# Moving a layer norm and a router out of the gap between two stages, and fetching router weights through device memory

## What was changed

- Centre, square, variance and router logits of the third norm are done for blocks 0 to 2 inside the second attention, some pairs after each block is complete; the root, the inverse and the routing chain for these three blocks follow at the last two pairs (`route 1`). Block 3 has its norm and a second routing chain of its own (`route 2`, 4 columns in place of 16) in units 0 to 11; the chain steps stand between the low halves of units 8 to 11.
- The weights are turned to 8 rows, stored to a tensor in device memory, and read back per unit with one row broadcast to 128 partitions, into a ring of six buffers. The selector matmuls and the ScalarE copies are gone. The second bias is a per-partition scalar, so the matmuls for its sum are gone too.
- `down` results go round three PSUM banks in place of two; `weigh` runs two to three units behind. The last unit is added directly in the final step.

```diff
@@ last_norm_tensor, last_norm_scalar, last_norm_vector: removed, with their calls
@@ route_tensor, route_vector, route_scalar: take n of
+        ROUTES = ((0, slice(0, TR)), (1, slice(0, TR - TC)), (1, slice(TR - TC, TR)))
@@ def weights_vector(dve, layer, c):
             dve.wait_ge(wT_raw, n)
+            if layer == 1:
+                dve.tensor_copy(wT1[:, chunk(c)], turned_weights(layer, c)[0:E, 0:TQ]).then_inc(w_turned, 1)
+                return
@@ second_attention_sync
             sp.wait_ge(ln_done, NQ - 1)
+            sp.dma_start(b2T[:, :], b2_1.rearrange("e d -> d e"), allow_slow_non_contiguous=True).then_inc(b2_in, 16)
...
+            def load_weights(k):
+                c, e = divmod(k, E)
+                if k >= WRING:
+                    sp.wait_ge(y_mul, k - WRING + 1)
+                sp.dma_start(weights[k % WRING], w_rows[e, chunk(c)].partition_broadcast(P)).then_inc(weights_in[k % WRING], 16)
...
+            store_weights(0)
+            sp.wait_ge(w_stored, 16)
+            for k in range(WRING):
+                load_weights(k)
+            store_weights(1)
+            store_weights(2)
+            sp.wait_ge(w_stored, 48)
+            for k in range(WRING, UNITS1):
+                if k == E * (NQ - 1):
+                    store_weights(NQ - 1)
+                    sp.wait_ge(w_stored, 16 * NQ)
+                load_weights(k)
...
@@ second_attention_scalar, pair
+                if p > TC and p % TC == 1:
+                    square(act, 3, p // TC - 1)
+                if left == 1:
+                    root(act, 3, 0, NQ - 1)
@@ second_attention_vector, pair
+                if p > TC and p % TC == 1:
+                    copy_centred(dve, 3, p // TC - 1)
...
+                if left == 1:
+                    invert_std(dve, 3, 0, NQ - 1)
...
+            def beside_route(step):
+                if step == 1:
+                    move_probabilities(NP2 - 1)
+                if step == 2:
+                    update(NP2 - 2)
+                if step == 4:
+                    scale(dve, 3, 0)
+                if step == 6:
+                    low_x(dve, 0)
+                if step == 7:
+                    normalize(NP2 - 1)
+                if step == 9:
+                    update(NP2 - 1)
+                if step in (11, 13, 15, 18):
+                    low(dve, 0, (11, 13, 15, 18).index(step))
+                if step == 17:
+                    copy_centred(dve, 3, NQ - 1)
+            for p in range(NP2 - 1):
+                pair(p, p % RING, p // RING, min(2, NP2 - 1 - p), first=p == 0)
+            route_vector(dve, 1, beside_route)
@@ second_attention_tensor, pair
+                if p > TC and p % TC == 2:
+                    route_tensor(pe, 1, p // TC - 1)
...
+                    if c == 0 and left == 0:
+                        pe.wait_ge(route_step, ROUTE_STEPS + 1)
+                    if c == CT and left == 0:
+                        pe.wait_ge(updated2, p)
+                        spread_scale(pe, 3, 0)
...
+                if p > 0 and p % TC == 0:
+                    centre(pe, 3, p // TC - 1)
+                if p > TC and p % TC == 1:
+                    pe.wait_ge(updated2, p)
+                    variance(pe, 3, p // TC - 1)
@@ mixture1_tensor
         def y1_bank(k):
-            return (ps_o if k % 2 else ps_m)[:, 0:TQ]
+            return (ps_t[:, 1, :], ps_m[:, :], ps_o[:, :])[k % 3][:, 0:TQ]
...
-            def spread(k):
-            def base(c):
...
+            up(0, 0)
+            up(0, 1)
+            turn_output(NP2 - 1)
+            up(0, 2)
+            up(0, 3)
+            centre(pe, 3, NQ - 1)
+            for k in range(1, UNITS1):
                 for f in range(FK):
                     up(k, f)
+                    if k == 1 and f == 1:
+                        variance(pe, 3, NQ - 1)
+                    if k == 2 and f == 0:
+                        weights_tensor(pe, 1, 0)
+                    if k in (3, 4) and f == 1:
+                        weights_tensor(pe, 1, k - 2)
+                    if k == 5 and f == 1:
+                        spread_scale(pe, 3, 1)
+                    if k == 7 and f == 1:
+                        route_tensor(pe, 1, NQ - 1)
+                    if k == 13 and f == 1:
+                        spread_scale(pe, 3, 2)
+                    if k == 17 and f == 1:
+                        spread_scale(pe, 3, NQ - 1)
+                    if k == 21 and f == 1:
+                        weights_tensor(pe, 1, NQ - 1)
+                    down(k - 1, f)
@@ mixture1_vector
+            def weigh(k):
+                c, e = divmod(k, E)
                 dve.wait_ge(y_done, k + 1)
+                dve.wait_ge(weights_in[k % WRING], 16 * (k // WRING + 1))
...
+                dve.scalar_tensor_tensor(out=total if e == 0 else prod, in0=y1_bank(k), scalar=b2T[:, e:e + 1], in1=weights[k % WRING],
+                                         op0=ALU.add, op1=ALU.mult).then_inc(y_mul, 1)
+                if 0 < e and k < LAST:
+                    dve.tensor_tensor(total, total, prod, ALU.add).then_inc(y_add, 1)
...
+            def beside_route(step):
+                k, f = 8 + (step - 1) // 5, (step - 1) % 5
+                if f < FK:
+                    low(dve, k, f)
+                else:
+                    behind(k)
```

More of the change, by code:

```diff
@@ L67 @@
 RING = 4
+WRING = 6
 HALF = 64
@@ L184, in flamingo @@
         whole = kst_f[:, 2 * FK * TQ:3 * FK * TQ].rearrange("p (f n) -> p f n", f=FK)
-        work = kst_f[:, 3 * FK * TQ:3 * FK * TQ + 4 * TQ].rearrange("p (s n) -> p s n", n=TQ)
-        x_halves = hl[:, :, :]
+        prod = kst_f[:, 3 * FK * TQ:3 * FK * TQ + TQ]
+        total = kst_f[:, 3 * FK * TQ + TQ:3 * FK * TQ + 2 * TQ]
+        x_halves = kv[:, :, :].rearrange("p a n -> p (a n)")[:, 0:T].bitcast(F16).rearrange("p (h t) -> p h t", h=2)
+        wT1 = sc_flat[0:E, 2 * S2:2 * S2 + T]
+        weights = [sc_flat[:, TQ * i:TQ * (i + 1)] for i in range(WRING)]
+        b2T = sb("b2T", [P, E])
         q2 = qbd_f[:, 4 * TR * E:4 * TR * E + 4 * HALF].bitcast(F16).rearrange("p (r h u n) -> p r h u n", r=2, h=2, u=2)
@@ L290, in flamingo @@
         w_low = sem("w_low")
[L291 to L294, removed]
+        w_turned = sem("w_turned")
+        w_stored = sem("w_stored")
+        weights_in = [sem(f"weights_in{i}") for i in range(WRING)]
+        b2_in = sem("b2_in")
         y_done = sem("y_done")
@@ L542, in weights_vector, with route_scalar, route_vector @@
                               ALU.subtract).then_inc(w_low, 1)
[L544 to L549, removed]
+        def route_scalar(act, n):
+            act.wait_ge(route_step, ROUTE_STEPS * n + ROUTE_EXP)
+            act.activation(rm[:, 3, ROUTES[n][1]], rm[:, 2, ROUTES[n][1]], ACT.Exp).then_inc(route_exp, 1)
+        def route_vector(dve, n, between):
+            layer, own = ROUTES[n]
+            count = own.stop - own.start
+            step = [ROUTE_STEPS * n]
+            a, b, c, d = (v[:, own, :] for v in rt)
+            m = [rm[:, i, own] for i in range(4)]
             def link(instruction):
@@ L571, in route_vector @@
[L571 to L586, removed]
@@ new lines, in one_hot @@
+                link(dve.tensor_reduce(m[1], dst, axis=AX.X, op=ALU.max))
+                link(dve.tensor_tensor(dst, dst, per_token(m[1]), ALU.is_equal))
+            dve.wait_ge(logits, (NQ, 2 * NQ - 1, 2 * NQ)[n])
+            dve.wait_ge(ln_inv, (NQ, 3 * NQ - 1, 3 * NQ)[n])
+            link(dve.tensor_tensor(a, logits_bank(n).rearrange("p (i e) -> p i e", e=E), per_token(std[0:RT, 1, own]), ALU.mult))
+            link(dve.tensor_tensor(a, a, rb_sb[0:RT, layer, :].unsqueeze(1).broadcast_to([RT, count, E]), ALU.add))
@@ new lines, in route_vector @@
+            one_hot(b, a, 0)
+            link(dve.scalar_tensor_tensor(out=c, in0=b, scalar=-3.0e38, in1=a, op0=ALU.mult, op1=ALU.add))
+            one_hot(d, c, 2)
+            link(dve.tensor_tensor(m[2], m[2], m[0], ALU.subtract))
+            assert step[0] == ROUTE_STEPS * n + ROUTE_EXP
+            dve.wait_ge(route_exp, n + 1)
+            link(dve.tensor_scalar(m[0], m[3], 1.0, None, ALU.add))
+            link(dve.reciprocal(m[1], m[0]))
+            link(dve.tensor_tensor(m[2], m[3], m[1], ALU.mult))
@@ L592, in flamingo @@
+            link(dve.tensor_tensor(b, b, per_token(m[1]), ALU.mult))
+            link(dve.tensor_tensor(d, d, per_token(m[2]), ALU.mult))
+            assert step[0] == ROUTE_STEPS * (n + 1)
+            dve.tensor_tensor(c, b, d, ALU.add).then_inc(routed, 1)
         PAIRS = E // 2
@@ L813, in second_attention_sync @@
                              x_out[:, TC * c:TC * (c + 1), :]).then_inc(stored, 16)
+            store_weights(0)
[10 more added lines that the diff above has]
+                load_weights(k)
+                if k % E == 2 and k > 2 * E:
+                    store_out(k // E - 2)
+            for c in range(2, NQ):
+                store_out(c)
```

(182 more changed lines are left out.)

142 lines of the change are left out of this document (58 added, 84 removed).

## What the kernel has to compute

```python
x = x + tanh(g_xattn[1]) * softmax(layernorm(x) @ ctx.T * scale) @ ctx      # 32 batches of 56 queries, 1500 keys, D = 128
n = layernorm(x)                                                            # 1792 tokens
logits = n @ W_router + b_router                                            # 8 experts
w = softmax over the two largest logits, 0 for the others
for e in range(8):
    h = relu(n @ W1[e] + b1[e])                                             # 512 hidden
    out += w[:, e] * (h @ W2[e] + b2[e])
x = x + tanh(g_ffn[1]) * out
```

## Where the time went without the edit

| what | value |
|---|---|
| median of three runs | 1144.69 us (1140.53 to 1146.36) |
| the profiled execution | 1145.49 us, span 1143.7 us |
| PE busy | 1085.7 us, 95% |
| VectorE busy | 787.8 us, 69% |
| ScalarE busy | 782.6 us, 68% |
| chain that ended last | PE 89%, SP queue 3%, VectorE 2%, ScalarE 2% |
| second attention, one pair (880.32 to 897.51 us holds two) | PE busy 17.19 of 17.19 us, DMA share 1.04 |
| mixture, steady (1048 to 1086 us) | PE busy 38.00, ScalarE 37.60, VectorE 30.85 of 38.00 us |

### Profiler output for the unedited kernel

One profiled execution on the slowest core, in us unless ns is written; L12 is line 12 of the kernel. 1 busy time (PEld: TensorE's weight loads), 2 busy tenths in 40 slices (PEclk: granted clock), 3 DMA queues, 4 the chain that ended last, 5 costly groups with the idle time before them and its releaser, 6 DMA issues.

```text
span 1143.7 us, 33972 instructions
## 1 busy us (share of the span) xinstructions
PE 1085.7 (95%) x13334; PEld 886.7 (78%) x13334; DVE 787.8 (69%) x2169; ACT 782.6 (68%) x1417; POOL 651.0 (57%) x635
## 2 busy tenths in 40 slices
PE   4579999999999999999999999999899999899997
PEld 3479989989899899899998998784678878445554
DVE  6547777777777777777777776736666663688886
ACT  5447767767677777776776766544455653899997
POOL 3578888888888888888888887617411100000000
PEclk9989999999999999999999999989999998999999
DMA  8754454444544445345345343249189990000000
GB/s 216 216 169 131 137 146 119 132 146 123 130 141 134 121 138 146 115 133 158 107 132 161 104 130 120 65 137 185 56 191 233 217 173 1 1 1 9 9 1 17
DMA packets 162079, 137.28 MB, mean 120 GB/s; under 512 B 35920, under 2 KB 137712, under 8 KB 161920
## 3 DMA queue, kind: packets, MB, share of 16 engines
q1 hardware_dynamic: 160912, 129.73, 43.6%
q10 hardware_dynamic: 1008, 5.38, 1.5%
HBM read 68.98 MB, written 8.03 MB: 67 GB/s over the span
## 4 chain that ended last, share of the span: by engine, by line
PE 89%; SPq 3%; DVE 2%; ACT 2%; DMA 1%; issue 1%; POOL 1%; DVEq 0%; ACTq 0%
PE ps_t L1694 25%; PE ps_o L1709 14%; PE ps_s L1684 14%; PE ps_s L1001 4%; PE ps_o L974 4%; PE ps_m L1652 3%; PE ps_m L1013 3%; PE ps_o L1013 3%; PE ps_t L755 3%; PE ps_s L933 3%; PE ps_t L955 2%; PE ps_m L1727 2%; SPq L379 2%; PE ps_t L1001 1%; PE ps_o L1718 1%
## 5 line engine op out<-in xcount | busy, mean ns | idle before, releaser
L1550 DVE CUSTOM_DVE_ANT_0 sc<-ps_s,bias_sb 128x500 f32<-128x500 f32 x672 | 442.0, 674 | 195.6 <-PE ps_s L1684 191.5
L1425 ACT ACTIVATE ptT<-ps_t 125x512 f32<-125x512 f32 x672 | 380.7, 611 | 199.8 <-PE ps_t L1694 191.7
L1694 PEld LDWEIGHTS ps_t<-id_sb,sc 128*125 128x125 f32 x2688 | 401.9, 189 | 23.5 <-issue 0.6
L1291 POOL TENSOR_SCALAR sc<-sc,negmax 128x1500 f32<-128x1500 f32 x224 | 339.7, 1516 | 122.1 <-DVE negmax L1558 118.4
L1694 PE MATMUL ps_t<-id_sb,sc 128*125 128x128 f32 x2688 | 405.6, 273 | 0.0
L1684 PE MATMUL ps_s<-kst,qbd 120*128 120x500 f16 x672 | 257.6, 385 | 14.7 <-POOL qbd L1274 8.8
L1709 PE MATMUL ps_o<-ptT,vp 125*32 125x112 f32 x6144 | 174.2, 262 | 0.4 <-issue 0.4
L1709 PEld LDWEIGHTS ps_o<-ptT,vp 125*32 125x32 f32 x6144 | 143.8, 110 | 15.7 <-issue 0.8
L1274 POOL TENSOR_TENSOR qbd<-qs,window_sb 120x280 f16<-120x280 f16 x160 | 100.6, 655 | 7.0 <-DMA qs<-q_hl 7.0
L1116 DVE TENSOR_TENSOR kst<-kst 128x448 f16<-128x448 f32 x128 | 77.6, 622 | 31.4 <-ACT kst L1094 30.7
L1684 PEld LDWEIGHTS ps_s<-kst,qbd 120*128 120x128 f16 x672 | 67.3, 100 | 40.4 <-POOL qbd L1274 15.9
(11 more groups left out here) (225 smaller groups left out, 1475.5 us busy)
## 6 DMA issues: line engine op xcount, KB each, us to landing
kst<-kT SPq DMA_DIRECT2D x240, 118.1 KB
kst<-hl SPq DMA_DIRECT2D x240, 118.1 KB
kv<-in_ctx_dram SPq DMA_DIRECT2D x24, 672.0 KB
kvx<-in_ctx_dram SPq DMA_DIRECT2D x12, 672.0 KB
kst<-in_ctx_dram SPq DMA_DIRECT2D x12, 672.0 KB
k_kept<-kT SPq DMA_DIRECT2D x8, 756.0 KB, 5.2
ptT<-k_kept SPq DMA_DIRECT2D x8, 756.0 KB, 8.5
normed<-in_ctx_dram SPq DMA_DIRECT2D x8, 672.0 KB
```

Source lines behind the costliest of these rows:

```text
L1291: pool.tensor_scalar(sc[:, s, :], sc[:, s, :], negmax[:, s:s + 1], 1.0, ALU.add, ALU.mult).then_inc(shifted, 1)
L1425: act.activation(turned(t, q), ps_t[0:KP, q, :].rearrange("p (c r) -> p c r", r=P), ACT.Exp).then_inc(probs, 1)
L1550: dve.tensor_tensor_reduce(out=sc[:, s, KT * j:KT * (j + 1)], in0=ps_s[:, j, 0:KT], in1=bias_sb[:, t, KT * j:KT * (j + 1)], scale=SCALE0, ...
L1694: last = pe.transpose(ps_t[0:KP, q, P * c:P * (c + 1)], sc[:, slot(n), KP * cc:KP * (cc + 1)], id_sb[:, :])
```

## A guess before measuring

The prediction took TensorE, busy 38.00 of 38.00 us in steady mixture units, as the limit. Its terms, 16.6 + 7.4 + 0.6 - 12.2 + 3 - 2, gave about 13 us gained: 1131 us forecast, between 1122 and 1141.

## Measured

Change in run time: -1.0%.

The changed kernel takes 1131.68 us, median of four runs (1131.17 to 1132.91), beside 1144.93 us for the kernel before: a ratio of 0.9896, interval 0.988 to 0.9913. Timed a second time on another chip it took 1131.81 us beside 1143.85 us: 0.9906, interval 0.987 to 0.9943. The profiled execution took 1131.65 us, its span is 1129.8 us against 1143.7 us before.

What follows compares the result with a forecast made beforehand.

Steps and rivals of the forecast that it cites:

- The gap of 18.1 us shrinks to 1.5 us: Between last attention matmul and first `up`: first block's `x` halves made under the last pair's matmuls, so 16.6 us go.
- The norm's matmuls are moved into full stretches, and paid again: Third norm's TensorE work, moved into stretches TensorE already fills: 3.3 us per block, four times 13.3, of which 12.2 new.
- The selector matmuls cost a slot of 0.186 us each: In the mixture units: 32 selector matmuls and 8 bias sums go, each taking a 0.186 us slot, 7.4 us gained.
- Start-up waits halve, 3 us: First 39 us of the mixture, TensorE idle 6.2 us beside the routing chain: waits stay at about half, 3 us gained.
- The second routing chain and the table switches cost 2 us: Second chain loads VectorE in units 8 to 11; the root's extra table switch falls in an attention pair: 2 us lost.
- The last add goes, 0.6 us: The last add goes, gaining about 0.6 us.
- The strongest way to slower, the trip of the weights through device memory, 20 us: First `weigh` held until banks fill; routing stalls last pair and units 8 to 11: 20 us; slower by over 0.5%: 0.05.

## Looking back

### Why the prediction was right

The forecast was 1131 us and the kernel took 1131.7 us, 13.3 us less than before. The main cause is the one forecast: the third layer norm and the routing chain of three blocks left the gap between the second attention and the mixture. With these put back behind the last pair, and all else as changed, the kernel took 1140.2 us: 8.5 us of the gain (9.5 us by the stages of the two profiles). That the sum came within a microsecond is partly luck, since errors of opposite sign met: a drain of 3.9 us was not foreseen and the tail grew where it was to shrink, while a loss of 2 us did not come, and 1 to 4 us of the timed gain lie outside the terms.

- *The gap of 18.1 us shrinks to 1.5 us.* Right. From the last transpose of the last pair to the first `up` it was 21.1 and 19.4 us in two profiles of the kernel before, and 4.7 us in both of the changed kernel: 14.7 to 16.4 us less. Between the forecast's own marks, the end of the last attention matmul and the first `up`, it was 18.1 and 16.3 us, and 0.2 us in the changed kernel: 16.1 to 17.9 us less, for 16.6 forecast; one spread of the scales, 1.1 us, now lies just ahead of these marks. Much of the old gap was not waiting but work at a low clock. The kernel before, the gap (us, busy us of TensorE first, granted clock behind the instruction counts):

```profile
953.00:971.00 18.00, 17.03 (x98) 15.35 (x99) 5.61 (x12) 4.30 (x7) 0.00 (x0) 0.72 0.00 1
```

  The router logits of one block took 0.79 us there at full clock, and 1.50 us from 960 us on, at 0.50. The same small matmuls are cheaper between large ones, at full clock.
- *The norm's matmuls are moved into full stretches, and paid again.* Right. On a stretch of the attention at full clock the change added 8.1 us, and with the moved matmuls of three blocks issued twice, some 6.5 us by their slots, it took 6.9 us more again. The context loads, at a DMA share near 1, hide none of it. A wait of over 1 us for a transfer shows in one profile alone, of the kernel before, arriving at 808.9 and not 814.9 us (1.3 us). It is not shown that the early arrival brings this: with the norm put back the attention began at 808.0 us and shows no such wait.
- *The selector matmuls cost a slot of 0.186 us each.* Right. With one more matmul of that size per unit the units took 5.8 us more for 32 than in the kernel with the moved matmuls issued twice, both at full clock in the units; 4.3 us as timed, against a changed kernel whose clock falls there. ScalarE, busy 37.60 of 38.00 us before, was not the limit.
- *Start-up waits halve, 3 us.* About right in size, but not by halving the waits: in the first 39 us of the units TensorE's idle time went from 6.2 to 4.5 us, and its granted clock from 0.96 to 1.00, which by an estimate (0.04 of 39 us) is worth another 1.6 us, so 3.3 us. (With the norm put back the units took 167.1 us, with it moved 162.0 us; but that kernel starts worse than the kernel before, at a clock of 0.90, so the 5.1 us between are not this term.)
- *The second routing chain and the table switches cost 2 us.* They cost nothing that shows, so this term of the forecast failed. In units 8 to 11 TensorE is busy 20.00 of 20.00 us (1002 to 1022 us). The table switches stand under matmuls, here on ScalarE's timeline in the last but one pair:

```profile
945.93 1.28 ACT L482 ACT_TABLE_LOAD   x1 [1.25 <-PE ps_m L466]
947.23 0.27 ACT L482 ACTIVATE std<-ps_m,eps_sb 112x12 f32<-112x12 f32 x1
...
949.65 1.28 ACT L891 ACT_TABLE_LOAD   x1
950.95 1.51 ACT L891 ACTIVATE sc<-ps_s,negmax 128x1500 f32<-128x1500 f32 x1
```

  The exponential ends at 952.46 us, and TensorE, busy with 48 matmuls of the pair until then, takes its result at 952.89 us. The Trainium skill, in "ScalarE: Activation LUTs", section "What ACT_TABLE_LOAD costs", gives 1283 ns for the load and some 1380 ns more for a drain; the trace agrees on the load, and shows 0.02 us between the second load and its neighbours on either side, so no drain.
- *The last add goes, 0.6 us.* Wrong: the tail grew from 6.9 to 8.9 us. The forecast left out that `weigh` now runs two units behind. When the last `down` ends, at about 1121.2 us, VectorE still has the last two units to weigh, where it had one before, and the final transposes wait 3.8 us, not 2.2, and then run at half clock (1.10 us, not 0.65):

```profile
1121.61 0.68 DVE L1207 SCALAR_TENSOR_TENSOR kst<-ps_t,b2T,sc 128x448 f32<-128x448 f32 x1
1122.33 0.62 DVE L1211 TENSOR_TENSOR kst<-kst 128x448 f32<-128x448 f32 x1
1122.99 0.69 DVE L1216 SCALAR_TENSOR_TENSOR resid<-kst,gates,resid 128x448 f32<-128x448 f32 x1
1123.59 0.68 DVE L1207 SCALAR_TENSOR_TENSOR kst<-ps_m,b2T,sc 128x448 f32<-128x448 f32 x1
```

- *Not in the forecast: the start of unit 16.* The low half of block 2's `x` is made behind the last low half of unit 15, and unit 16 begins with it, so the whole pipeline drains: 2.0 us of waiting and 1.9 us of half clock. The kernel before has no wait of TensorE there. With the half made at the start of unit 15 the units took 158.1 us, 3.9 less.
- *The strongest way to slower, the trip of the weights through device memory, 20 us, came only in a mild form.* No wait of TensorE or VectorE in the mixture is put down to those reads. But the three banks did run full: TensorE waited 1.4 us twice for the first two weighed results. The first read was issued at 975.99 us and landed 4.2 us later, at 980.2 us, and the first `weigh` started at 980.58 us, as VectorE came from the last low half of the unit:

```profile
975.99 2.71 SPq L817 DMA_DIRECT2D sc<-w_rows  x6
...
DMA to landing us min/median/max: 4.2/4.2/4.2
...
980.04 0.63 DVE L1189 TENSOR_TENSOR kst<-kst 128x448 f16<-128x448 f32 x1
980.58 0.68 DVE L1207 SCALAR_TENSOR_TENSOR kst<-ps_t,b2T,sc 128x448 f32<-128x448 f32 x1
```

  So VectorE's order of work set that start, but the read was through only 0.4 us before: in another order this `weigh` could not have started more than 0.4 us earlier.

From the first score matmul of the attention to the end, the profiles went from 328.8 and 331.5 us to 320.0 and 320.1 us, 8.7 to 11.5 us. By stages, the gap gave 14.7 to 16.4 us and the units 4.0; the attention took 8.1 us at full clock and the tail 2.0: 8.6 to 10.3 us. The 4.0 us of the units are a balance: 7.4 for the selectors and bias sums (at the slot that the runs bear out) and 3.3 for the start, less 3.9 at unit 16, which leaves 2.8 us for the norm of the fourth block and the spreads put there, a rest that was not measured by itself. With the 8.1 us in the attention and the one spread of 1.1 us that the gap's stage holds, the moved work comes to 12.0 us for 12.2 forecast.

The timed medians differ by 12.0 and 13.3 us. The 1 to 4 us left over are not settled: the first score started at 808.0 to 814.9 us over eight profiles, and two of the kernel before are too few to say whether it starts later as a rule. The two latest starts, 814.9 us in the kernel before and 813.6 us in the changed kernel with the half of `x` made earlier, are the two profiles whose clock fell at 755 to 765 us. What the weights' new way brings net was not isolated: the kernel that keeps it and puts the norm back is at 0.9983 of the kernel before, interval 0.9961 to 1.0005, with the drain and the longer tail in it.

### What to carry to other kernels

When the engine that sets the pace is full in both stages and nearly idle or at half clock in the gap between them, moving the small work of the gap into the stages gains about the gap less the work at full clock; both are read from the rows, and held here to a microsecond or two. After such a move, look at each place where a unit's first input is made last in the unit before, and at the end: the work that was moved or delayed comes back there as a drain. When two kernels differ by 1%, cut both traces at the same marks and compare stages, since a stage that the change doesn't touch can carry 6 us.

### What the runs showed of the hardware

The granted clock fell at different places in two executions of one program: in one at 755 to 765 us, where TensorE had been busy without a break from 750 us on, to 0.86 and then 0.50; in the other only behind a wait of 3.3 us at the start of the attention, to 0.89 over ten microseconds. A third profile, of the changed kernel with the half of `x` made earlier, shows the first place again, with 0.76 and 0.56, so the fall there is not the kernel before's own. The wait of 3.3 us stands in all eight profiles; behind it the clock fell in six and stayed at 1.00 in two, the first of the kernel before and the one with the norm matmuls issued twice. Behind the same wait of some 2.0 us at unit 16 it fell in both profiles of the changed kernel and with the norm put back, and stayed at 1.00 with the norm matmuls issued twice and with one more matmul per unit. The Trainium skill, in "TensorE: Matmul & The Clock Gate", section "Part 1: The HAM clock gate", says that the number of matmuls at the low clock at a kernel's start varies between runs of one kernel; these traces show the like in the middle of a kernel, with 0.86 and 0.50 in one profile of the kernel before where the other shows 1.00. Such a fall cost 1.5 us at the start of the attention, 1.7 to 1.9 us at unit 16 and, by an estimate from the two granted clocks, some 3 us at 755 us. That is the size of the effects that one experiment is to separate.
